# An edge sort, its experts and a finish on one core: one sorting stage instead of three, and a finish that sums by TensorE

## The diff under test

The words, the sort and the last merges become one block. The experts of five tiles run before any step of the sort is handed out, those of the other tiles are spread over the sort and the last merges together. The second product of an expert takes the hidden values as weights, in blocks of 128 tokens, so that the outputs lie with the tokens on the partitions, and without the bias. The stores and loads of the sorted keys go out on GpSimd's queue. In Ends the shifts are spread over three chunks instead of four, and two of the five groups of products move to the chunk ahead of the last. The finish multiplies a whole tile of kept outputs by its gates in one product of VectorE; TensorE sums the experts, the residual and the gated bias in PSUM, turning the tile on the way, and ScalarE copies it out. The gates are made for 12, 8, 8 and 4 turns of gathers instead of 8, 8, 8 and 8.

```diff
-    STEPS, GAPS, AHEAD = EXPERTS * HID, EXPERTS * HID, 3
+    STEPS, GAPS, AHEAD, EARLY = EXPERTS * HID, EXPERTS * HID, 3, 5
...
-                pe.matmul(self.y_ps[:, e % 2, :], self.weights.w2[:, e, f, :], self.hh[:, g % 2, :], start=(f == 0), stop=(f == HID - 1)).then_inc(S["y"], 1)
+                for b in range(BLKS):
+                    last_y = pe.matmul(self.y_ps[:, e % 2, b*P:(b+1)*P], self.hh[:, g % 2, b*P:(b+1)*P], self.weights.w2[:, e, f, :],
+                                       start=(f == 0 and b == 0), stop=(f == HID - 1 and b == BLKS - 1))
+                last_y.then_inc(S["y"], 1)
...
-        act.activation(self.kept[:, r % 2, e, :], self.y_ps[:, e % 2, :], ACT.Identity, bias=self.weights.b2[:, e:e+1]).then_inc(self.S["kept"], 1)
+        act.activation(self.kept[:, r % 2, e, :], self.y_ps[:, e % 2, :], ACT.Copy).then_inc(self.S["kept"], 1)
...
-        UNITS = COL_BITS * (COL_BITS + 1) + PART_BITS * (1 + 2 * (PAIRS + 1) + PART_BITS - 1 + 2 * (COL_BITS - 1))
+        UNITS = (COL_BITS * (COL_BITS + 1) + PART_BITS * (1 + 2 * (PAIRS + 1) + PART_BITS - 1 + 2 * (COL_BITS - 1))
+                 + 1 + 2 * (PAIRS + 1) + 2 * (PART_BITS - 1) + 2 * (COL_BITS - 1))
...
+            pool.wait_ge(spent, 1)
+            pool.dma_start(high_flat.rearrange("(p f) -> p f", f=EDGE_COLS), upper[P - HALF // EDGE_COLS:P, :]).then_inc(away, 16)
+            pool.wait_ge(away, 16)
+            pool.dma_start(u_a[:, :], high_flat.rearrange("(p f) -> p f", p=P)).then_inc(u_back, 16)
+            pool.wait_ge(spent, 2)
+            pool.dma_start(low_rows, final_low[0][:, :]).then_inc(away, 16)
+            pool.wait_ge(spent, 3)
+            pool.dma_start(high_flat.rearrange("(p f) -> p f", p=P), final_high[0][:, :]).then_inc(away, 16)
+            pool.wait_ge(away, 48)
...
+                settle()
+                go(v.tensor_tensor(b[:, :], a[:, :], upper[:, :], ALU.min))
+                go(v.tensor_tensor(upper[:, :], a[:, :], upper[:, :], ALU.max)); settle()
+                v.sem_inc(spent, 1)
+                yield
+                a, b = b, a
+                yield from cross(a, b)
+                a, b = b, a
+                for s in range(PART_BITS - 1, 0, -1):
+                    yield from step(a, b, 1 << (s - 1))
+                    a, b = b, a
...
-                pace = Pace(sorting_on, UNITS, other.ROUNDS * other.GAPS)
-                for r in range(other.ROUNDS):
+                pace = Pace(sorting_on, UNITS, (other.ROUNDS - other.EARLY) * other.GAPS)
+                for r in range(other.EARLY, other.ROUNDS):
                     other.vector(v, r, pace)
             run(sorting_on)
             a, b = final
-            settle()
-            go(v.tensor_tensor(b[:, :], a[:, :], upper[:, :], ALU.min))
-            go(v.tensor_tensor(upper[:, :], a[:, :], upper[:, :], ALU.max)); settle()
-            v.sem_inc(spent, 1)
...
+                other.start_tensor(pe)
+                for r in range(other.EARLY):
+                    other.tensor(pe, r, lambda: None)
+                pace = Pace(turning_on, UNITS, (other.ROUNDS - other.EARLY) * other.GAPS)
+                for r in range(other.EARLY, other.ROUNDS):
...
-    BITS = (range(0, 4), range(4, 8), range(8, 11), range(11, SHIFT_BITS))
+    BITS = (range(0, 5), range(5, 9), range(9, SHIFT_BITS))
...
+        return range(0, 2) if k == CHUNKS - 1 else range(2, self.BLOCKS // self.GROUP)
...
+        if k >= CHUNKS - 1:
+            if self.x and k == CHUNKS - 1:
+                pe.wait_ge(self.x.S["stt"], EXPERTS * TOKEN_TILES)
+            for g in self.groups(k):
+                pe.wait_ge(S["hot"], g + 1)
+                for m in range(GROUP):
+                    last = pe.matmul(self.pos_ps, self.values[g][:, m*P:(m+1)*P], self.tables[g][:, m, :], start=(g == 0 and m == 0), stop=False)
+            if k == CHUNKS:
+                pe.wait_ge(S["hot"], BLOCKS // GROUP + 1)
+                pe.matmul(self.pos_ps, self.corner[:, :], self.rims[:, :], start=False, stop=True).then_inc(S["hit"], 1)
...
+def finish_lower(nc, io, mid_d, out_d, kept_d, res_d, agg, pos_i, gathers):
+    PER, TURNS = 2 * BLKS, HIS // (2 * BLKS)
+    GROUPS = (12, 8, 8, 4)
...
+        out_ps = ps("out_ps", [P, 2, TOK]); gate_ps = ps("gate_ps", [P, HIS * EXPERTS]); gt_ps = ps("gt_ps", [P, 4, P])
...
+        def tiles_at(k):
+            i = next(i for i in range(len(GROUPS) + 1) if i == len(GROUPS) or k < FIRST[i + 1])
+            if i == 0:
+                return []
+            first, count = TILES[i - 1], TILES[i] - TILES[i - 1]
+            if i == len(GROUPS):
+                return list(range(first, first + count)) if k == TURNS else []
+            n, j = GROUPS[i], k - FIRST[i]
+            return list(range(first + count * j // n, first + count * (j + 1) // n))
...
+                def load(t):
+                    u = t % 4
+                    sp.dma_start(kept[:, u, :, :, :].rearrange("p e b c -> p e (b c)"), kept_d[t]).then_inc(S["ld%d" % u], 16)
+                    sp.dma_start(xm[:, u, :], mid_d[t // 2, :, (t%2)*TOK:(t%2+1)*TOK]).then_inc(S["ld%d" % u], 16)
+                def store(t):
+                    sp.wait_ge(S["fin"], t + 1)
+                    sp.dma_start(out_d[t // 2, :, (t%2)*TOK:(t%2+1)*TOK], o[:, t % 4, :]).then_inc(S["st%d" % (t % 4)], 16)
+                for t in range(4):
+                    load(t)
+                for t in range(TOKEN_TILES):
+                    if t + 4 < TOKEN_TILES:
+                        sp.wait_ge(S["turned"], t + 1)
+                        load(t + 4)
+                    if t:
+                        store(t - 1)
+                store(TOKEN_TILES - 1)
...
+                for k in range(TURNS):
+                    pool.wait_ge(S["idx"], k + 1)
                     need(pool, S["agg"], k - 1)
                     for c in range(PER):
+                        pool.indirect_dma_start(trow[:, k % 2, c, :], None, res_d,
+                            bass.IndirectOffsetOnAxis(ap=tidx[:, k % 2, c:c+1], axis=0)).then_inc(S["tg%d" % (k % 2)], 16)
...
+                for t in range(TOKEN_TILES):
+                    i = group_of(t)
+                    if t == TILES[i]:
+                        pe.wait_ge(S["gated"], i + 1)
+                        need(pe, S["gt"], i)
+                        for n in range(CHUNKS_BEFORE[i + 1] - CHUNKS_BEFORE[i]):
+                            last = pe.transpose(gt_ps[:, n, :], weights.g[:, n*CHUNK:(n+1)*CHUNK, :].rearrange("p b e -> p (b e)"), ident[:, :])
+                        last.then_inc(S["gtp"], 1)
+                        if t == 0:
+                            pe.wait_ge(S["brows"], 1)
+                        pe.wait_ge(S["gt"], i + 1)
+                    u, j = t % 4, t % 2
+                    need(pe, S["fin"], t - 1)
+                    pe.wait_ge(S["ld%d" % u], 32 * (t // 4 + 1))
+                    pe.matmul(out_ps[:, j, :], ident[:, :], xm[:, u, :], start=True, stop=False)
+                    for b in range(BLKS):
+                        col = t * BLKS + b
+                        pe.matmul(out_ps[:, j, b*P:(b+1)*P], brow[:, col % CHUNK, :], gt[:, col // CHUNK, :], start=False, stop=False)
+                    pe.wait_ge(S["mul"], t + 1)
+                    for b in range(BLKS):
                         for e in range(EXPERTS):
+                            last = pe.matmul(out_ps[:, j, b*P:(b+1)*P], kept[:, u, e, b, :], ident[:, :], start=False, stop=(b == BLKS - 1 and e == EXPERTS - 1))
+                    last.then_inc(S["turned"], 1)
...
+                def evict(upto):
+                    for t in range(done[0], upto):
+                        u = t % 4
+                        act.wait_ge(S["turned"], t + 1)
+                        need(act, S["st%d" % u], 16 * (t // 4))
+                        act.activation(o[:, u, :], out_ps[:, t % 2, :], ACT.Copy).then_inc(S["fin"], 1)
+                    done[0] = max(done[0], upto)
...
+                for i in range(len(GROUPS)):
+                    evict(TILES[i] - 3)
+                    weights.scalar(act, i, COLS_OF[i])
+                    evict(TILES[i])
+                    act.wait_ge(S["gtp"], i + 1)
+                    n = CHUNKS_BEFORE[i + 1] - CHUNKS_BEFORE[i]
+                    act.activation(gt[:, CHUNKS_BEFORE[i]:CHUNKS_BEFORE[i+1], :], gt_ps[:, 0:n, :], ACT.Copy).then_inc(S["gt"], 1)
+                evict(TOKEN_TILES)
...
+                def weigh(t):
+                    u = t % 4
+                    v.wait_ge(S["ld%d" % u], 32 * (t // 4 + 1))
+                    gates = gate_ps[:, t*EXPERTS*BLKS:(t+1)*EXPERTS*BLKS].unsqueeze(2).broadcast_to([P, EXPERTS * BLKS, P])
+                    flat = kept[:, u, :, :, :].rearrange("p e b c -> p (e b) c")
+                    v.tensor_tensor(flat, flat, gates, ALU.mult).then_inc(S["mul"], 1)
...
+                indices(0)
+                for k in range(TURNS):
+                    if k + 1 < TURNS:
```

(189 more changed lines are left out.)

270 lines of the change are left out of this document (107 added, 163 removed).

## The program it belongs to

```python
x = x + conv_block(layernorm_over_channels(x))       # 64 images, 128 channels, 32 x 32
t = tokens(x)                                        # 65536 tokens of 128 channels; M = 65536 in h
# ffn(layernorm(t)):
h = (x_flat @ W_gat).reshape(M, HEADS, NUM_EXPERTS)  # 4 heads, 4 experts
src = concatenate([edge_index[0], loops]); dst = concatenate([edge_index[1], loops])   # 524288 edges
e = leaky_relu(a_src[src] + a_dst[dst])
ee = exp(e - segment_max(e, dst)[dst])
alpha = ee / segment_sum(ee, dst)[dst]
agg = segment_sum(h[src] * alpha[:, :, None], dst) + b_gat
scores = layernorm(agg).reshape(M, HEADS, NUM_EXPERTS).mean(1)
topk_s, topk_i = top_k(scores, 2); w = softmax(topk_s)
for ei in range(NUM_EXPERTS):
    g = where(topk_i == ei, w, 0.0).sum(-1)
    hh = gelu(x @ W1[ei] + b1[ei])                   # 128 -> 256
    out = out + g[..., None] * (hh @ W2[ei] + b2[ei])  # 256 -> 128
t = t + out
```

## Baseline

| what | value |
|---|---|
| measured time, median | 8,943.4 us |
| profiled execution, its own time | 8,939.67 us |
| its span | 8,937.9 us |
| PE, DVE, ACT, POOL busy | 3,473.0, 3,842.3, 1,988.6, 5,388.0 us |
| gathers of the attention (POOL, x4352) | 4,629.0 us, 1,064 ns each |
| hidden products (PE, x1024), granted clock near 1 | 524.2 us, 594 ns each |
| second products (PE, x1024), granted clock near 1 | 524.4 us, 594 ns each |
| gathers of the finish (POOL, x256) | 261.0 us, 1,020 ns each |
| moved | 532.42 MB, mean 60 GB/s |

### Profiler output for the unedited kernel

The page is one execution under the profiler, slowest core; times in us unless marked ns, Lnnn a source line. Parts: engine busy times, 40 slices in busy tenths (PEclk is TensorE's granted clock), DMA queues, the critical chain, the costliest instruction groups (busy, mean ns, idle before and its releaser), DMA issues. The chain is left out here.

```text
span 8937.9 us, 45998 instructions
## 1 busy us (share of the span) xinstructions
PE 3473.0 (39%) x9579; PEld 1626.4 (18%) x9579; DVE 3842.3 (43%) x7346; ACT 1988.6 (22%) x3855; POOL 5388.0 (60%) x4840
## 2 busy tenths in 40 slices
PE   7888498991012222222222222222223222222134
PEld 4565244440000111011110110111101010100001
DVE  7888798788331212121212121212121212144498
ACT  6777255551011111111111110101010101001011
POOL 4555000001777777777777777777777777777452
PEclk8888699995555656656656656565666565656555
DMA  3343222220111111111111111111111111111166
GB/s 105 120 125 115 70 96 75 82 86 33 18 43 33 42 35 42 35 42 34 42 35 37 39 37 40 37 40 37 40 36 41 36 41 35 41 32 37 44 222 205
DMA packets 344241, 532.42 MB, mean 60 GB/s; under 512 B 159307, under 2 KB 236026, under 8 KB 319098
## 3 DMA queue, kind: packets, MB, share of 16 engines
q1 hardware_dynamic: 196514, 473.73, 15.2%
q0 software_dynamic: 147552, 56.95, 5.5%
HBM read 299.88 MB, written 230.45 MB: 59 GB/s over the span
## 5 line engine op out<-in xcount | busy, mean ns | idle before, releaser
L1136 POOL DMA_INDIRECT e_got<-rows,e_index x4352 | 4629.0, 1064 | 1456.0 <-issue 1456.0
L1594 PE MATMUL ex_y_ps<-ex_hh,w_w 128*128 128x512 f32 x1024 | 934.3, 1067 | 4143.2 <-issue 2577.9
L1629 DVE SCALAR_TENSOR_TENSOR ex_z<-ex_y_ps,w_b,ex_gate 128x512 f32<-128x512 f32 x192 | 144.1, 751 | 3256.4 <-remote 1924.9
L1594 PEld LDWEIGHTS ex_y_ps<-ex_hh,w_w 128*128 128x128 f32 x1024 | 295.9, 318 | 4624.3 <-issue 4115.9
L1612 ACT ACTIVATE ex_hh<-ex_hid_ps,w_b 128x512 f32<-128x512 f32 x512 | 322.5, 684 | 2550.3 <-remote 1756.6
L1126 POOL DMA_INDIRECT e_head<-rows,p_first x1 | 1.2, 1177 | 1194.1 <-issue 1194.1
L1576 PE MATMUL ex_hid_ps<-ex_tn,w_w 128*128 128x512 f32 x1024 | 639.6, 759 | 92.8 <-DMA ex_tn<-norm 67.9
L493 PE MATMUL o_hid_ps<-o_tn,w_w 128*128 128x512 f32 x1024 | 524.2, 594 | 72.0 <-DMA o_tn<-norm 72.0
L1232 DVE TENSOR_TENSOR_SCAN e_out<-e_near,e_out,e_wgt 128x64 f32<-128x64 f32 x1088 | 335.5, 364 | 459.5 <-issue 452.1
L506 PE MATMUL o_y_ps<-o_hh,w_w 128*128 128x512 f32 x1024 | 524.4, 594 | 14.7 <-ACT o_hh L524 14.7
L524 ACT ACTIVATE o_hh<-o_hid_ps,w_b 128x512 f32<-128x512 f32 x512 | 351.0, 687 | 364.8 <-PE o_hid_ps L493 364.8
(11 more groups left out here) (365 smaller groups left out, 6010.3 us busy)
## 6 DMA issues: line engine op xcount, KB each, us to landing
e_got<-rows,e_index POOLq DMA_INDIRECT x4352
kept<-o_kept SPq DMA_DIRECT2D x64, 1024.0 KB, 4.5
ex_gate<-gate SPq DMA_DIRECT2D x64, 1024.0 KB
c_kept<-kept SPq DMA_DIRECT2D x64, 1024.0 KB
sums<-e_out SPq DMA_DIRECT2D x68, 768.0 KB
m_xin<-in_x_dram SPq DMA_DIRECT2D x64, 512.0 KB, 4.6
mid<-m_xm SPq DMA_DIRECT2D x64, 512.0 KB, 2.9
norm<-m_tn SPq DMA_DIRECT2D x64, 512.0 KB, 4.9
```

The source lines that it names most:

```text
L1136: pool.indirect_dma_start(got[:, at % 2, c, :], None, rows_d, bass.IndirectOffsetOnAxis(ap=index[:, at % 2, c:c+1], axis=0)).then_inc(S["g ...
L1594: last = pe.matmul(self.y_ps[:, :], self.weights.w2[:, e, f, :], self.hh[:, e % 2 * HID + f, :], start=(f == 0), stop=(f == HID - 1))
```

## Timing with the edit

The kernel needs nearly the same time, 0.3% less.

The kernel after takes 8,919.77 us (median), the kernel before 8,945.48 us on the same chip: a ratio of 0.997 with a 95% interval of 0.9962 to 0.9978, or 26 us faster. 8,858 us was forecast: the sign was right, the size was not, 26 us instead of 85.

The account below looks back on a forecast made before the run. PE was taken to set the sort's time behind the first crossing and, about level with the DMA, the finish's tiles. Sort -50, places -10 and finish -25 took 8,943 to 8,858 us, likely between 8,785 and 8,930.

Parts of the forecast that it names:

- The sorting stage: Sort, words and last merges: PE and DVE coupled behind the first crossing take 665 us, stage ends at 2,077 instead of 2,130, minus 50 us.
- The short products: Second (y) product of an expert: eight short records cost about 0.93 us where two long ones cost 0.85.
- The positions of the ends: Places: two of five groups of one-hot products move ahead of the last chunk, minus 10 us.
- The clock in the finish: Finish, strongest way to slower: clock stays at 0.50, 10.7 us a tile, about 9,180 us in all; slower had 0.11.
- The tiles and the stalls: Finish: 64 tiles at 5.6 us take 358 us, and stalls at the later gates 30 us.
- DVE no longer binds: Finish: one product of about 2.3 us a tile replaces DVE's 5.3 us; PE gets 5.4 us, about what the DMA needs.
- The late start: Finish, ahead of its first tile: 12 turns of gathers take 116 us and gates 32.

## Review

### Why the prediction was right in the sort and wrong in the finish

The main cause: the new finish takes 609.8 us where the old one took 571.0. Its first tile is weighed 153.6 us behind the first gather of the finish instead of 110.6, 43 us later, and the tiles behind it give only 4 us of that back, 456.2 us to the end instead of 460.4, where 388 had been forecast. They win so little because a tile was no cheaper, 5.33 us on TensorE for 5.17 on VectorE, and because the losses between tiles stayed: 107 us, 55 at the gates of the later groups and 52 beside GpSimd's gathers, where the old finish lost 123, 90 and 33 of them. With the later gathers left out, 2 of the 52 us stay, the finish takes 561.8 us, and the kernel goes from a ratio of 0.997 to the kernel before to one of 0.9908. That the kernel came out faster at all it owes to the work ahead of the finish.

- **The sorting stage, forecast at -50 us: right.** The forecast counted the work of TensorE and VectorE behind the first crossing (626 and 620 us), and the trace has 623.6 and 615.2 us busy from 1,400 to 2,080 us. The 626 is a little more than its printed terms, 40 tiles at 14.1 us and 16 crossings at 3.6 us, which are 622. The first key is decoded 50.3 us sooner. The stage itself was said to end at 2,077 us instead of 2,130; VectorE's last step in it ended at 2,103.6 us instead of 2,154.4, so both ends had been put 24 to 27 us too early; that these errors cancel in the difference is in part luck. With the sorting stage alone changed, the kernel took 0.9953 of the time before (0.9936 to 0.9969), and its sort ended at the same point.
- **The short products, forecast at 0.93 us for eight: near.** 231 records fit in 40 us at full clock. A tile has 16 long records at 0.42 us and 64 short ones, 80 in all or 13.9 us, so eight short ones take 0.89 us; 14.1 us a tile had been forecast. The sixteen records that this was partly read from have 24 columns and not 128, so that it came so near is in part luck.
- **The positions of the ends, -10 us: right**, 31.5 us instead of 42.2.
- **The clock in the finish: right.** The strongest way to slower was that it stays at the lower level, 0.50 of full speed (1.2 GHz), at 685 us for the tiles. With TensorE full it is granted 0.97 to 1.00 (2.4 GHz). It does fall when TensorE waits: at the gates of the second group the products behind a wait of 15.73 us ran at 0.50, a pair of 512 columns in 2.08 us instead of 1.02, so a part of what is lost at the gates is the clock.
- **The tiles and the stalls, forecast at 388 us from the first tile to the end (64 tiles at 5.6 us, and "stalls at the later gates 30"): the step that failed, far too small.** 456 were measured, 68 more, and that is nearly all by which the finish missed its forecast of 536 us (the old one had been taken at some 560 and took 571.0). The 30 us stand against 55 at the later gates and 52 beside the gathers. At the gates TensorE stands still because the next group's gates are a serial chain on VectorE, and a tile more beside it hardly helps: with ScalarE copying out ahead of the exponential, the wait for the copies fell from 36.8 to 7.9 us, 19 us of wait for the gates came in their place, and the kernel took 0.9963, 6 us less only.
- **"DVE no longer binds": true, but worth nothing.** The forecast had 5.3 us a tile for VectorE before and 5.4 us for TensorE after, so relief for VectorE alone could not make a tile cheaper, and did not: 5.17 against 5.33 us. With the bias products left out, the tile fell to 4.43 us and the kernel to 0.9924, which shows that TensorE is the one that binds; with the kept loads halved nothing was won (0.9973), so the DMA does not.
- **The late start, forecast at 148 us: right in size**, measured 153.6. What was not set beside it is that the old finish had its first tile after 110.6 us, so this term alone is 43 us slower. It can't simply be undone: with groups of 8 turns, as before the change, the first tile came after 106 us, but the finish took 631.2 us and the kernel 0.999. With the same groups of 8, the new finish takes 525 us from its first tile to the end and the old one 460.
- **The gaps beside the gathers: not thought of.** Outside the gates, tiles that should take 5.33 us take 6 to 11 us, in some stretches every third, and single ones 13.6 and 21.6 us. Products then come 0.7 to 2.1 us apart and wait for nothing that the profile shows. The gaps are not the loads' traffic: they stay with a third less of it, and the longest stands where the DMA carries the gathers alone. They need the gathers: with those of turns 12 to 31 left out, 0.6 us of such gaps are left of 30.5. The old finish lost 33 us beside the gathers too, where VectorE handled the gathered rows between its tiles.
- **Why gathers do that is not settled.** One reading is that TensorE's instructions arrive late. This finish is unrolled, with 84 records a tile on TensorE (42 of products and 42 of weight loads), where the old one had loops. The Trainium skill's page "Runtime: NRT & Kernel Launch", section "Instruction fetch mechanics", says that instructions are refilled in blocks of 256; by that, an estimate, a block lasts 256 / 84 = 3 tiles, and 64 tiles are 21 blocks. The trace has 21 transfers of some 16 KB on one instruction queue behind 8,455 us, with the late gathers and without them. With half of the loads the slow tiles were, counted from 0, tiles 2, 5, 9, 11, 14, 17 and 21, about three apart. The page calls the cost of a block's boundary "mostly hidden": without the gathers this case agrees (0.6 us of gaps), and no run shows whether the gaps beside them are that cost. Against the reading stands that no such transfer is in the trace from 8,614 to 8,652 us, around the slowest tile, so none was under way in it or ended it. That tile recovers about when the gathers pause. No run had TensorE's tiles in a loop, so the cause stays open.

### What to carry to other kernels

Moving work off the engine that binds gains only what the next engine is cheaper by: put the two times of one unit of work side by side before any gain is written down, and ask in the same line when the first unit can start and what each serial step between groups of them costs, in the old kernel as well as in the new one. A long unrolled stream on TensorE beside a stream of indirect DMAs from GpSimd is not priced by an undisturbed unit; look for tiles with "issue" gaps in a trace where both run. A gain from filling an engine that idles beside another one, as in the sort here, can be read off well: count both engines' work behind the point where they meet.

### What the hardware showed that was not expected

- With 128x128 f32 blocks as weights, each record of a 128-column product follows the last one after 0.112 us at full clock: 32 of them span 3.74 us up to the last one's end, and the new tile's 42 records take 5.33 us. Weight loads of about 0.2 us each are hidden behind the products before them.
- TensorE's products slowed to one every 0.7 to 2.1 us for 16 us (8,630 to 8,646 us) while GpSimd issued a gather every 1.25 us (the last at 8,641.9 us) and the DMA carried 9 GB/s on average in that stretch; with the gathers left out no such stretch was left.
- With TensorE idle from about 1,334 to 1,400 us, ahead of the first crossing, the granted clock fell to 0.50 and was at 0.96 in the 40 us behind it, so that the fall cost the sort little.
